# Two-layer sparse graph attention on one core: the owner masks' second and third pass move from ScalarE to VectorE as one compare

**Profiler page.** One profiled execution on the slowest core, in us unless ns is written; L12 is line 12 of the kernel. 1 busy time (PEld: TensorE's weight loads), 2 busy tenths in 40 slices (PEclk: granted clock), 3 DMA queues, 4 the chain that ended last, 5 costly groups with the idle time before them and its releaser, 6 DMA issues.

```text
span 1581.7 us, 22568 instructions
## 1 busy us (share of the span) xinstructions
PE 1106.8 (70%) x6257; PEld 876.2 (55%) x6257; DVE 992.1 (63%) x4076; ACT 962.1 (61%) x2808; POOL 1090.0 (69%) x1137
## 2 busy tenths in 40 slices
PE   6977778788777877887866365665565566566656
PEld 4653556565555655555556354555555565565555
DVE  7995688878887887787785244444434444443444
ACT  5663768787777877877778644444444444444432
POOL 2246777777767777766776477777777777777774
PEclk9997888999989898999987678777778877767787
DMA  9999999999989999999932122222222222222222
GB/s 366 424 377 398 379 407 406 408 379 404 407 338 393 404 408 375 405 398 404 397 113 54 47 59 61 58 61 60 58 61 61 58 61 59 62 58 61 61 60 44
DMA packets 90988, 359.56 MB, mean 227 GB/s; under 512 B 23909, under 2 KB 36584, under 8 KB 58088
## 3 DMA queue, kind: packets, MB, share of 16 engines
q1 hardware_dynamic: 49128, 277.05, 43.5%
q0 software_dynamic: 34816, 72.49, 18.2%
q10 hardware_dynamic: 6912, 8.52, 1.5%
HBM read 345.25 MB, written 12.72 MB: 226 GB/s over the span
## 4 chain that ended last, share of the span: by engine, by line
POOL 57%; issue 21%; DMA 10%; PE 6%; DVE 4%; ACT 1%; SPq 0%; POOLq 0%; ACTq 0%; DVEq 0%
POOL arena L520 19%; POOL arena L938 14%; POOL arena L515 13%; POOL arena L946 10%; DMA arena<-in_adj_dram 7%; DMA arena<-tab,idx_shared 2%; PE ps L1000 2%; PE ps L981 1%; PE ps L1037 1%; DMA tab<-arena 1%; PE ps L1039 0%; DVE bst L1334 0%; DVE norm L1354 0%; PE ps L987 0%; DVE arena L1418 0%
## 5 line engine op out<-in xcount | busy, mean ns | idle before, releaser
L938 POOL DMA_INDIRECT arena<-tab,idx_own x320 | 322.1, 1007 | 110.8 <-issue 96.0
L520 POOL DMA_INDIRECT arena<-tab,idx_own x320 | 302.5, 945 | 97.5 <-issue 97.5
L1000 PE MATMUL ps<-arena,fold 128*128 128x512 fp8e4 x1024 | 284.5, 419 | 56.3 <-DMA arena<-in_adj_dram 56.1
L536 PE MATMUL ps<-ident,arena 128*128 128x128 f32 x704 | 147.1, 384 | 209.5 <-DMA arena<-tab,idx_shared 209.5
L946 POOL DMA_INDIRECT arena<-tab,idx_shared x224 | 213.1, 951 | 104.6 <-issue 54.6
L515 POOL DMA_INDIRECT arena<-tab,idx_shared x224 | 213.5, 953 | 87.2 <-issue 67.9
L536 PEld LDWEIGHTS ps<-ident,arena 128*128 128x128 f32 x704 | 130.0, 281 | 222.9 <-DMA arena<-tab,idx_shared 222.9
L588 ACT ACTIVATE arena<-arena,negm 128x517 f32<-128x517 f32 (+1 forms) x64 | 56.8, 887 | 266.2 <-DVE negm L654 263.4
L1190 ACT ACTIVATE prod<-prod,arena 128x128 f32<-128x128 f32 x536 | 206.5, 390 | 0.0
L1000 PEld LDWEIGHTS ps<-arena,fold 128*128 128x128 bf16 x1024 | 94.7, 101 | 200.6 <-DMA arena<-in_adj_dram 81.5
L644 DVE SCALAR_TENSOR_TENSOR arena<-ps,s_all,arena 128x512 f32<-128x512 f32 (+1 forms) x112 | 66.9, 633 | 207.9 <-PE ps L536 190.9
(11 more groups left out here) (197 smaller groups left out, 2501.3 us busy)
## 6 DMA issues: line engine op xcount, KB each, us to landing
arena<-in_adj_dram SPq DMA_DIRECT2D x256, 1024.0 KB
arena<-tab,idx_own POOLq DMA_INDIRECT x640, 2.6
arena<-tab,idx_shared POOLq DMA_INDIRECT x448, 2.6
tab<-arena ACTq DMA_DIRECT2D x16, 260.0 KB, 7.5
tab<-tw ACTq DMA_DIRECT2D x32, 130.0 KB
res<-in_x_dram SPq DMA_DIRECT2D x8, 512.0 KB, 11.6
out_dram<-arena SPq DMA_DIRECT2D x64, 64.0 KB, 1.6
prod<-in_L_gnn_Wq_dram SPq DMA_DIRECT2D x1, 64.0 KB
```

Of the source, the lines that this page charges most:

```text
L520: pool.indirect_dma_start(out=GO[q][:, s, :], out_offset=None, in_=tab1, in_offset=bass.IndirectOffsetOnAxis(ap=idx_own[:, t, s:s + 1], ax ...
L536: last = nc.tensor.matmul(T_ps[c // 4][:, c % 4 * P:(c % 4 + 1) * P], GS[h % 2][:, first + c, D:D + 1].to_broadcast([P, P]), ident[:, :], ...
L938: pool.indirect_dma_start(out=G[t % GR][:, s, :], out_offset=None, in_=tab0, in_offset=bass.IndirectOffsetOnAxis(ap=idx_own[:, t, s:s + 1] ...
L1000: last = nc.tensor.matmul(keys_ps[t % 2], fold[:, PIECE_BITS * f + b, :], ring8[m % RING][:, b * WORDS:(b + 1) * WORDS], start=False, stop ...
```

**Old kernel.**

- median of three runs: 1582.21 us (1578.77 to 1583.13)
- profiled execution, its own time: 1583.45 us
- span of its records: 1581.7 us
- granted TensorE clock, mean: 0.837
- busy share PE / VectorE / ScalarE / GpSimd: 70% / 63% / 61% / 69%
- moved by DMA: 359.56 MB, mean 227 GB/s

**Task.**

```python
h = jnp.maximum(_layernorm(x), 0.0)                  # x: (8192, 128), adj: (8192, 8192) int32, about 8 edges a row
x = x + L0(h, adj)
h = jnp.maximum(_layernorm(x), 0.0)
x = x + L1(h, adj)

def L0(features, adj):                               # N = 8192
    Qn = _cos_normalize(features @ Wq.T)
    Kn = _cos_normalize(features @ Wk.T)
    att = softmax(where(adj > 0, Kn @ Qn.T, NEG), axis=1)
    prop = att @ features                            # rows without an edge keep their features
    return 0.5 * prop + 0.5 * features

def L1(h_in, adj):
    h = h_in @ W.T + b_W
    e = leaky_relu((h @ a1)[:, None] + (h @ a2)[None, :] + b_a, 0.2)
    return softmax(where(adj > 0, e, NEG), axis=1) @ h
```

**Patch.** ScalarE used to make a mask in three passes: the absolute distance from the middle, a ReLU with a very large scale against the row's reach, and a second ReLU that turns the result round. Now ScalarE makes the distance alone. VectorE, in its turn for tile t behind the selection and the key scan, compares the distances of tile t + 2 with half of the row's count. The semaphore of the mask counts one instead of three per tile. One small VectorE instruction per pair of tiles is added for the half; the one that makes `reach` stays.

```diff
 # ScalarE
-                def masks(t):
+                def distances(t):
                     first, n = span(t)
                     r = R[t % 2][:, 0:n * P]
                     act.wait_ge(s_took, t // 2 + 1)
                     if t >= 2:
                         act.wait_ge(s_E, sets(t - 1))
-                    nc.scalar.activation(r, iota[:, 0:n * P], ACT.Abs, bias=middle[:, t:t + 1]).then_inc(s_R, 1)
-                    act.wait_ge(s_R, 3 * t + 1)
-                    nc.scalar.activation(r, r, ACT.Relu, bias=reach[:, t:t + 1], scale=OUT).then_inc(s_R, 1)
-                    act.wait_ge(s_R, 3 * t + 2)
-                    nc.scalar.activation(r, r, ACT.Relu, bias=1.0, scale=-1.0).then_inc(s_R, 1)
+                    nc.scalar.activation(r, iota[:, 0:n * P], ACT.Abs, bias=middle[:, t:t + 1]).then_inc(s_away, 1)
...
                     if t + 2 < T:
-                        masks(t + 2)
+                        distances(t + 2)
 # TensorE, owners(t)
-                    pe.wait_ge(s_R, 3 * v + 3)
+                    pe.wait_ge(s_R, v + 1)
 # VectorE, compact(i)
                     link.add(nc.vector.tensor_scalar(reach[:, two], of, -0.5 * OUT, 0.5 * OUT, ALU.mult, ALU.add))
+                    link.add(nc.vector.tensor_scalar(half[:, two], of, 0.5, None, ALU.mult))
...
+                def masks(t):
+                    first, n = span(t)
+                    r = R[t % 2][:, 0:n * P]
+                    dve.wait_ge(s_away, t + 1)
+                    nc.vector.tensor_scalar(r, r, half[:, t:t + 1], None, ALU.is_lt).then_inc(s_R, 1)
...
+                masks(0)
+                masks(1)
                 for t in range(-1, T):
...
                     if t == -1:
                         extract(late[0])
                         extract(late[1])
+                    if 0 <= t < T - 2:
+                        masks(t + 2)
                     if t >= 5:
                         finish(t - 5)
                     if t in decoded:
```

More of the change, by code:

```diff
@@ L124, in adjacency_layers @@
         spill = sb("spill", [P, NQ, 1 + QT])
-        middle, reach = sb("middle", [P, T]), sb("reach", [P, T])
+        middle, reach, half = sb("middle", [P, T]), sb("reach", [P, T]), sb("half", [P, T])
         code0 = sb("code0", [P, 2, 2, TOP])
@@ L417, in adjacency_layers @@
         s_R, s_E, s_Eev, s_idx = sem("owner_mask"), sem("owner_rows"), sem("owner_rows_copied"), sem("shared_idx_written")
-        s_own, s_last = sem("own_idx_written"), sem("last_own_gathered")
+        s_own, s_last, s_away = sem("own_idx_written"), sem("last_own_gathered"), sem("owner_distances")
         s_g = [[sem(f"{tag}_gathered_{q}") for q in range(GR)] for tag in ("own", "spill")]
@@ L1252, in _ @@
                 act.wait_ge(s_edge, 32)
-                masks(0)
-                masks(1)
+                distances(0)
+                distances(1)
                 for t in range(T):
```

**Estimate beforehand.** Adjacency loads were taken to bound the kernel until about 800 us, with gains only in the tail to 860 us. 1582 us minus 2 to 3, plus 0 to 1, gave 1580.5 us, range 1571 to 1591.

**Outcome.** Slower: a run takes 0.98% more time than it did.

The changed kernel takes 1597.6 us in the median of nine runs (1593.23 to 1599.74), the kernel before 1580.98 us (ten runs). The ratio is 1.0098, with a 95% interval of 1.0084 to 1.0112: slower by 16 us. The profiled execution took 1593.72 us against 1583.45 before, so the two traces show 10 of the 16 us. All of these 10 us lie in the first layer: its last gather is issued at 875.0 us where it was 865.1. One execution further down, of the kernel in which VectorE compares for tiles 0 to 45 only, took 2399.15 us where its others took 1585.00 to 1594.36; nothing here shows why, and the ratio leaves it out.

What follows compares the result with a forecast made beforehand.

Steps and rivals of the forecast that it cites:

- the likeliest case no change: Whole kernel: time within 0.3% of the kernel before, chance 0.50; faster by over 0.3% had 0.28, slower 0.22.
- That the first layer lives under its loads, and engine waits lie in their shadow: Until about 800 us adjacency loads bound the kernel; PE's 24.7 us of mask waits would yield no more than 2 us.
- The compare's duration, 0.5 to 0.95 us: VectorE's added pass over 128x768 per row tile: 0.5 to 0.95 us each, 30 to 60 us in all.
- What it costs, "0 to 1 us" in sum: VectorE's added pass and wait, mostly in the shadow of later shared-gather waits (60.6 us): 0 to 1 us added.
- The wait for the distances, 0.4 us: VectorE's turn, behind the key scan: scan finished at 694.6 us, distances end at 694.97, so 0.4 us of waiting.
- The 2 to 3 us of gain in the tail: From 800 to 860 us, an earlier mask shortens each of GpSimd's three shared-index waits by about 1 us.
- The strongest way to the other side: Late tiles' joint scan, decode and compaction turns: about 1 us in some eight turns slows folds and loads; 1590 us, slower 0.22.

**Why the prediction was wrong.**

The forecast was 1580.5 us, a range of 1571 to 1591, and the likeliest case no change; measured were 1597.6 us, 0.98% slower (0.84 to 1.12%).

The main cause: VectorE executes its program in order, and the change put both 0.64 us of work (over 768 columns) and a wait for another engine into its turn for every tile. What VectorE makes later in the turn comes later; in the traces it is the decoding and compaction, from which TensorE takes the spill counts (how many neighbours go into shared slots) that it needs before it goes on with the folds, and the folds free the loads' ring. TensorE's wait for these counts rose from 38.4 to 67.4 us between 300 and 780 us. With both put into the kernel before, and ScalarE's work left as it was, the kernel was 0.79% slower (0.49 to 1.09%), which is most of the 0.98%. The two intervals overlap, so the runs do not show that there is a rest to explain.

- **That the first layer lives under its loads, and engine waits lie in their shadow.** Right as an average, wrong as a licence. The folds' wait for loads was 56.1 us in all before, under 1 us a tile, and after the change 25.9 us. The step that failed here was to read a DMA share of 0.98 to 1.02 as slack of the other engines: in the kernel that is 16 us slower it is 0.98 to 1.02 again, while 398 GB/s became 391 from 500 to 700 us. That the six pieces of the ring keep the share up while the folds come late is an explanation that fits; no run varied the ring. The folds' wait is no gauge by itself either: with the compare moved to the end of VectorE's turn it was 56.5 us, and the kernel as slow.
- **The compare's duration, 0.5 to 0.95 us, from two-input passes of 384 columns at 484 ns.** Right in size: 640 ns over 768 columns and 540 over 512, 39.3 us in all. The 484 ns was misread: it is the mean of passes over 384 columns (552 ns) and over 256 (415 ns), which that row lumps together.
- **What it costs, "0 to 1 us" in sum, since VectorE has 60.6 us of waits for shared gathers to hide it in.** This term failed, and it is the main one: with the wait and the work put in and nothing else changed, the cost was 10.3 us by the medians (1593.73 against 1583.44). The waits exist, but 20.3 of the 60.6 us lie behind 640 us, and there they lie in every second turn. From tile 48 on scan, decoding and compaction fall into one turn: before, those heavy turns took 13.3 us or a little more each, the light ones about 10.4, and the gathered rows are waited for in the light ones. Seven heavy turns went from 93.9 to 102.4 us in sum, the six light ones between them from 62.6 to 62.9. With the compare's work alone put into it, the kernel before took 0.32% more (0.16 to 0.48%).
- **The wait for the distances, 0.4 us.** Read from one turn, and mis-sized. It is 29.6 us in all, and up to 2.95 us in a heavy turn, in which the distances come behind ScalarE's scores of another tile. The wait alone, put into the kernel before, cost 0.21% (0.04 to 0.39%).
- **The 2 to 3 us of gain in the tail.** They did not come: GpSimd waited for shared indices 12.1 us there instead of 6.8. And 107 us of ScalarE passes taken away bought nothing that these runs can show: the kernel that keeps them beside VectorE's new wait and work was 0.79% slower, the one without them 0.98%. TensorE's wait for the masks fell only from 24.7 to 19.4 us between 300 and 780 us, as the mask now came from VectorE behind its wait.
- **The strongest way to the other side.** It named the mechanism, no shadow in the late tiles' common turn, and gave 1590 us from about 1 us in each of eight turns. With VectorE's compare for the last 18 tiles alone the kernel took 1592.45 us, 9.1 us over before, so that size held. It missed the rest: the compare for the first 46 tiles alone took 1590.06 us, 6.7 us over before. So the right mechanism was in the prediction, as a rival with a chance of 0.22 and not as the forecast, and it covered the late half of the loss alone.

The cost of the first 46 tiles is measured (0.23 to 0.56%) but less well located. In that kernel's trace the spill counts of tiles 46 and 47 are 2.7 us late and those of tiles 62 and 63 only 1.9, while its span is 4.9 us longer. Of the other 3 us, 2.5 lie between the last gather of the first layer and the first of the second (22.7 us, 20.2 before), where ten matmuls of the last tile took 2.37 us instead of 1.28. The kernel with the compare for the last 18 tiles shows it too (23.0 us), and so does the one with the wait alone (21.3); the changed kernel does not (20.1). So this part need not come from the early compares, and in this execution no more than 2 us show in the tiles. Whether the other executions have it, no trace shows. And putting the compare behind the decoding and compaction was no remedy: 1596.95 us, with TensorE waiting only 13.1 us for the counts, but 60.6 us for masks from 300 to 780 us.

TensorE's granted clock, lower in the changed kernel (0.86 against 0.91 from 500 to 700 us), is not the main cause. Two executions of the kernel before had a mean clock of 0.827 and took 1582.97 and 1583.74 us; the changed kernel took 1593.23 us at a mean of 0.840.

**What to carry to other kernels.**

Where engines walk through tiles in order, price an added instruction in the turn in which its engine is fullest, not by its busy share or its summed waits: 82% busy hid turns in which VectorE worked nearly 95% of the time (88.7 of 93.9 us in seven of them). An added wait can cost on top of the added work when independent work stands behind it, and moving it only helps if the consumer of what is made behind the wait can take the result later. A DMA share near 1 does not show that the engines behind it have time to spare: here it was 0.98 to 1.02 both in the kernel before and in one 16 us slower. How long the consumer waits for its loads says more (under 1 us a tile before), but it too can stay as it is while the kernel gets slower. What showed the loss was the time at which one step, the spill counts, is reached, tile by tile, in both kernels.

**What the runs showed that was not expected.**

The wait for another engine and the compare's work cost 0.21% and 0.32% alone, and 0.79% together, each put into the kernel before. The intervals overlap with a plain sum, so that they are more than additive is suggested, not shown. In the late stretch the traces point the same way: from pair 23 to pair 31 (tiles 46 and 47 to tiles 62 and 63) the spill counts slip by 1.8 us with the wait, by 4.6 us with the work and by 7.0 us with both, in one execution each; that is little more than their sum of 6.4 us.
